# Filler products on TensorE in eleven short groups of a decoder layer's self-attention

## The diff under test

In groups 0, 3, 5, 7, 16, 17, 19, 20, 21, 22 and 23, TensorE executes two bf16 products (128 x 128 weights of ones, 512 columns) into bank 7 before the scores of the next group. Their result is read by nobody. Where an earlier content of bank 7 may still be read, the products wait for its reader first.

```diff
+FILL = (0, 3, 5, 7, 16, 17, 19, 20, 21, 22, 23)
...
+            def fill(gg):
+
+                if gg == 0:
+                    pe.wait_ge(g_const, 18)
+                if gg in (3, 5):
+                    pe.wait_ge(a_prep, A_PREP + (1 if gg == 3 else 2))
+                if gg == 7:
+                    pe.wait_ge(v_prep, V_PREP + 2)
+                if gg == G:
+                    pe.wait_ge(a_set, 5)
+                if gg == WO_0 + 1:
+                    pe.wait_ge(v_za, 1)
+                for n in range(2):
+                    pe.matmul(bank[:, 7, :], ones_bf[:], before[:].unsqueeze(1).broadcast_to([P, T, P]), start=True, stop=True)
...
                 if gg == Q_1:
                     piece(1, 1, 0, Q)
+                if gg in FILL:
+                    fill(gg)
                 if gg + 1 < NB * G:
                     scores_a(gg + 1)
```

## The computation

```python
q, k, v = (split_heads(x @ W + b) for W, b in ((Wq, bq), (Wk, bk), (Wv, bv)))   # 16 heads of 8
scores = jnp.einsum('bhid,bhjd->bhij', q, k)
rel = jnp.einsum('bhid,pd->bhip', q, rel_key)
bias = jnp.take_along_axis(rel, rel_idx, axis=3)          # rel_idx = clip(j - i + 255, 0, 255)
logits = jnp.where(causal, (scores + bias) * scale, -jnp.inf)
attn = jax.nn.softmax(logits, axis=-1)
out = jnp.einsum('bhij,bhjd->bhid', attn, v)
x = _layernorm(x + out @ Wo + bo)
```

## The kernel as it stood

| what | value |
|---|---|
| time, median of 3 runs | 520.07 us (520.05 to 520.19) |
| profiled execution, its own time | 524.67 us |
| its span in the trace | 522.9 us |
| mean granted TensorE clock | 0.943 |
| busy: TensorE / its weight loads | 470.4 us (90%) / 364.0 us (70%) |
| busy: VectorE / ScalarE / GpSimd | 371.5 (71%) / 276.0 (53%) / 180.3 us (34%) |
| chain that ended last | TensorE 59%, VectorE 16%, "issue" 10%, ScalarE 8%, GpSimd 4% |

### Its profile

One profiled execution on the slowest core, in us unless ns is written; L12 is line 12 of the kernel. 1 busy time (PEld: TensorE's weight loads), 2 busy tenths in 40 slices (PEclk: granted clock), 3 DMA queues, 4 the chain that ended last, 5 costly groups with the idle time before them and its releaser, 6 DMA issues.

```text
span 522.9 us, 13773 instructions
## 1 busy us (share of the span) xinstructions
PE 470.4 (90%) x5023; PEld 364.0 (70%) x5023; DVE 371.5 (71%) x1075; ACT 276.0 (53%) x781; POOL 180.3 (34%) x313
## 2 busy tenths in 40 slices
PE   6878999995988997699999999999999999999891
PEld 3655766673655665578888888897788888888440
DVE  2323676754776677988888988857888888973476
ACT  2234566553565562466765667625666666662151
POOL 2335667646665451312222222212212222120044
PEclk9757999986999999899999999999999999999886
DMA  3320100000010000000000000000000000000001
GB/s 80 68 58 3 27 3 6 7 4 6 4 44 2 23 1 1 20 3 22 20 20 16 6 21 23 22 3 21 21 2 21 20 20 2 1 2 3 0 0 41
DMA packets 34219, 8.74 MB, mean 17 GB/s; under 512 B 19746, under 2 KB 34164, under 8 KB 34164
## 3 DMA queue, kind: packets, MB, share of 16 engines
q1 hardware_dynamic: 32276, 7.70, 6.6%
q10 hardware_dynamic: 1888, 0.30, 0.3%
HBM read 6.94 MB, written 1.06 MB: 15 GB/s over the span
## 4 chain that ended last, share of the span: by engine, by line
PE 59%; DVE 16%; issue 10%; ACT 8%; POOL 4%; DMA 1%; ACTq 1%; DVEq 0%; SPq 0%; POOLq 0%
PE bank L666 14%; PE bank L863 9%; PE bank L969 8%; PE bank L740 6%; ACT prob_b L549 5%; PE bank L755 4%; DVE stat_b L1213 4%; PE bank L848 2%; PE bank L1062 2%; DVE stat_a L1138 2%; PE bank L793 2%; ACT prob_a L524 2%; PE bank L966 2%; POOL prob_a L388 2%; PE bank L939 1%
## 5 line engine op out<-in xcount | busy, mean ns | idle before, releaser
L549 ACT ACTIVATE prob_b<-bank,stat_b 128x544 f32<-128x544 f32 x128 | 91.4, 714 | 105.0 <-DVE stat_b L1213 101.3
L401 POOL TENSOR_SCALAR prob_b<-prob_b,stat_b 128x544 f32<-128x544 f32 x64 | 45.9, 718 | 184.1 <-DVE stat_b L1219 184.1
L524 ACT ACTIVATE prob_a<-bank,stat_a 128x32 f32<-128x32 f32 (+15 forms) x128 | 61.2, 485 | 73.7 <-DVE stat_a L1138 72.4
L1213 DVE TENSOR_REDUCE stat_b<-bank 128x1 f32<-128x544 f32 x128 | 86.6, 718 | 11.9 <-PE bank L863 10.4
L1138 DVE TENSOR_REDUCE stat_a<-bank 128x1 f32<-128x32 f32 (+15 forms) x128 | 50.9, 430 | 45.7 <-PE bank L755 45.7
L388 POOL TENSOR_SCALAR prob_a<-prob_a,stat_a 128x32 f32<-128x32 f32 (+15 forms) x128 | 61.1, 491 | 60.3 <-DVE stat_a L1144 60.1
L666 PE MATMUL bank<-ident,prob_b 128*128 128x128 f32 (+1 forms) x576 | 75.8, 277 | 0.0
L969 PE MATMUL bank<-probT_a,v_pair 128*64 128x128 f32 x1024 | 70.0, 279 | 0.0
L666 PEld LDWEIGHTS bank<-ident,prob_b 128*128 128x128 f32 (+1 forms) x576 | 60.7, 139 | 9.8 <-issue 5.3
L969 PEld LDWEIGHTS bank<-probT_a,v_pair 128*64 128x64 f32 x1024 | 54.6, 136 | 7.7
L666 PE MATMUL bank<-ident,prob_a 128*128 128x128 f32 (+3 forms) x320 | 49.5, 298 | 2.0 <-POOL prob_a L388 1.5
(11 more groups left out here) (181 smaller groups left out, 832.3 us busy)
## 6 DMA issues: line engine op xcount, KB each, us to landing
w_pair<-in_L_xattn_Wkv SPq DMA_DIRECT2D x32, 64.0 KB, 2.0
q_pos<-q_scratch SPq DMA_DIRECT2D x120, 4.0 KB
w_pair<-in_L_xattn_Wq SPq DMA_DIRECT2D x16, 64.0 KB, 1.9
w_pair<-in_L_xattn_Wm SPq DMA_DIRECT2D x16, 64.0 KB, 2.0
q_scratch<-outT_b SPq DMA_DIRECT2D x2, 256.0 KB, 3.2
xwo_sb<-in_L_xattn_Wo SPq DMA_DIRECT2D x1, 512.0 KB
we_sb<-in_L_ffn_W SPq DMA_DIRECT2D x1, 512.0 KB
out_x<-prob_a SPq DMA_DIRECT2D x2, 256.0 KB, 2.3
```

Of the source, the lines that this page charges most:

```text
L401: pool.tensor_scalar(row, row, stat_b[:, 2, 0:1], 1.0, ALU.mult, ALU.mult).then_inc(g_nb, 1)
L524: act.activation(prob_a[gg % 2][:, t, 0:n], bank[:, t, 0:n], ACT.Exp, bias=stat_a[:, 0, gg % 2, t:t + 1], scale=1.0, accum_out=stat_a[:, 1 ...
L549: act.activation(prob_b[i][:, h, :].rearrange("p (c n) -> p c n", c=2), bank[:, 2 * h:2 * h + 2, 0:KH], ACT.Exp, bias=stat_b[:, 0, h:h + 1 ...
L1213: dve.tensor_reduce(stat_b[:, 0, h:h + 1], bank[:, 2 * h:2 * h + 2, 0:KH], AX.XY, ALU.max, negate=True).then_inc(v_maxb, 1)
```

## Measured

The edit hardly moved the run time (+0.50%).

The kernel became slower: median 524.88 us against 522.42 us before, 20 executions each. Three of the 20 after, of 596.47, 597.39 and 1697.40 us, fell in a slower state and are left out of the ratio and of all that follows; the median of the other 17 is 524.52 us. The ratio is 1.0050 (95% interval 1.0028 to 1.0071), or 2.6 us. The kernel before is itself spread over 519.4 to 524.9 us, and the three executions that gave 520.07 us lie in its lower third.

What follows compares the result with a forecast made beforehand. No one engine was taken to bound self-attention's short groups: the chain passes between TensorE, VectorE, ScalarE and GpSimd. 520.1 + 3.5 (products and a wait) - 1.5 (swallowed) - 0.5 (clock) = 521.6 us, range 517.0 to 523.8.

Steps and rivals of the forecast that it cites:

- Products on the path: Groups 5, 7, 16, 17, 21, 22: pairs ahead of ready scores cost 6 x 0.5 = 3.0 us; free in waits.
- The wait of group 7: In group 7 TensorE also waits for VectorE's write of kT, ending at 59.04: 0.5 us more.
- Waits that swallow: Waits for other engines standing behind the products swallow 1.5 of the 3.5 us added.
- The clock: Self-attention's short groups: bursts may keep TensorE's clock up; one half-microsecond burst seems too little, so only 0.5 us credited.
- The strongest way to the other side: Group 0's pair fills the 0.93 us wait, clock never falls, 20 to 35 us runs faster: some 5 us off, 516.5.
- The starting point: Whole kernel before the change: the sum starts from 520.1 us.

## Review

### Why the prediction was right in direction and wrong in size

The forecast was 521.6 us, with a range from 517.0 to 523.8: 520.1 us as the start, 3.5 us for the products and a wait, less 1.5 us that other waits would swallow and 0.5 us for the clock. Measured were 524.88 us. Two terms were mis-sized, the start by about 2 us and the swallowing by about 1 us; the mechanism held.

The main cause of the slowdown is TensorE time put ahead of work that was ready: the pairs in groups 5, 7, 16, 17, 21, 22 and 23, with one new wait for VectorE in group 7. A pair is the two products of one group. (Times "at an equal clock" below are offsets of a line through all executions, since one kernel's time moves by 0.28 us for each 0.001 of mean granted clock.) With pairs in the seven groups that have no wait, the kernel took 1.0054 times the time before (1.0026 to 1.0082), as much as with all eleven (1.0050); with pairs in the four waiting groups alone it took 1.0009 (0.9977 to 1.0041); with four products in the seven groups it took 1.0120 (1.0073 to 1.0168).

**Products on the path: right.** The forecast priced a pair at 0.5 us by halving a float32 pair's 1.02 us. At the full clock a pair delays the next scores by 0.42 us (from the scores of group 17 to those of group 18 it was 2.61 us before and is 3.03 us after). The forecast counted six groups as paid, without group 23, where the scores of the next group come only 0.06 us later (4.16 us before, 4.22 us after). It held the pairs of the waiting groups to be free; those measured +0.4 ± 0.6 us at an equal clock.

**The wait of group 7: right.** The forecast had 0.5 us for VectorE's write of kT. The trace after shows 0.59 us of idle TensorE ahead of the pair, and 1.20 us more, wait and pair together, from the scores of group 7 to those of group 8 (3.78 us before, 4.98 us after). With all the waits and no products the kernel took 0.7 ± 0.6 us more at an equal clock, so the waits are the smaller part.

**Waits that swallow: a step that failed.** The forecast let waits behind swallow 1.5 of its 3.5 us, and gave no row for that figure. The seven groups cost 2.9 ± 0.6 us at an equal clock, so about 0.6 us was swallowed by that count, and 14 further products cost 3.4 ± 0.9 us where their delays in one group give 7 x 0.42 = 2.9 us. The swallowing is seen above all in groups 22 and 23: in the two traces the scores of group 22 to those of group 25 lie 12.78 us apart before and 12.80 us after, with pairs in 22 and 23 between them, and the scores of group 25 wait for GpSimd both times (0.76 us before, 0.67 us after). But in the kernel before TensorE was continuously busy around groups 5 and 7, and there a pair has nothing to hide in. An estimate from the traces gives the measured size: four groups (5, 16, 17, 21) at the 0.42 us of group 17, 1.20 us for group 7 and 0.02 us for 22 and 23 are 2.9 us.

**The clock: right about the burst; the credit is not shown.** The forecast credited 0.5 us because a half-microsecond burst in a wait of three seemed too little. The mean granted clock was 0.9528 after and 0.9516 before, 0.0012 ± 0.0028 apart, worth 0.3 ± 0.8 us, so neither the 0.5 us nor nothing at all can be ruled out. In the profiled execution after, the scores of group 20 fell to the lower clock (0.90 us against 0.54) in spite of the pair ahead of them. With pairs in the four waiting groups alone the mean clock was 0.9507; with 3, 6, 8 and 8 products in the same four it was 0.9611, so it was the size of the bursts that failed, not the place.

**The strongest way to the other side did not come about.** The pair in group 0 was to keep the clock from falling. The clock fell as the pair began (the pair took 0.98 us, against 0.59 us at the full clock), and the stretch from 22 to 26 us had a granted clock of 0.50 as before.

**The starting point: the step that failed most.** The sum began at 520.1 us, from three executions. The kernel before takes 522.0 us in the mean of 52 and moves with the clock, from some 524.7 us at a mean clock of 0.943 to 518.8 us at 0.962. A sign of it was at hand: the profiled execution had taken 524.67 us at a clock of 0.943, and the forecast did not ask why. This, not the mechanism, put the measured 524.88 us out of the range: from 522.42 us, the median measured beside the change, the same sum gives 523.9 us and its range reaches to 526.1 us. Against its own base the change is +2.6 us where +1.5 us was forecast, and about 0.9 us of the difference is the swallowing.

What stays open: what the pairs of groups 5 and 21 cost by themselves, as the clock there differs between the traces, and whether the longer bursts make the kernel faster (0.9946 to 1.0011).

### What to carry to other kernels

Filler work is free only where its engine has nothing ready: read, group by group, whether the row behind it has an idle time and a releaser, and leave out the groups that have none. A filler that must wait for its bank brings a second cost, the wait that it moves ahead of ready work. Where the clock wanders from one execution to the next, compare times at an equal mean clock, or two single traces will show the opposite of the truth, as here (522.3 us against 522.9 us). The same holds for the start of a forecast: three executions that agree within 0.14 us can lie 2 us off the mean of 52.

### What the runs showed of the hardware

The mean granted clock of the same kernel differs between executions, 0.943 to 0.962 for the kernel before, and its time with it, by 0.28 us for 0.001. The falls come at different places: the scores of group 1 ran at the lower clock in both profiled executions (0.69 us), but the scores of group 4 ran at the full clock after (0.54 us) and at the lower before (0.91 us). The Trainium skill's page "TensorE: Matmul & The Clock Gate", part 1 on the clock gate, says that the window in which activity is watched runs freely and isn't reset when a kernel starts. The differences between these executions agree with it, though no run here shows the window itself.

Eight bf16 products of 512 columns took 1.90 us and two took 0.59 us, or (1.90 - 0.59) / 6 = 0.22 us for each further one at the full clock. The Trainium skill's page "TensorE: Matmul & The Clock Gate", in its section "Wait — 56ns, not 53.3ns?", gives 215.7 ns from start to start for 512 columns at the full clock; the trace agrees (0.22 us).

TensorE can be fully busy at the lower clock: from 22 to 26 us it was busy for 4.00 of 4.00 us, at a granted clock of 0.50, both before and after.
